# A transformer layer on one core: four changes of order at its seams

## The chip, the cores and the metric

The kernel runs on 1 core of a Trainium2 chip. A core has TensorE (PE, with its weight loads shown as PEld), VectorE (DVE), ScalarE (ACT), GpSimd (POOL) and SyncE (SP), which work side by side and wait for each other by semaphores. SP, ACT and POOL can also issue DMAs. The metric is the device time in microseconds (us); of the kernel before it is 1624.28 us, the median of 3 runs (1623.82 to 1624.45).

## The reference

Tokens x (2 sequences of 2048, width 256) go through one attention layer with 16 heads of 16 and one gated layer (hidden width 768), each followed by a sum and a layer norm. The attention has two kinds: DOT (ordinary causal softmax attention) and GEO, whose queries and keys are normalised exterior products ("lines") of four-vectors.

```python
q, k, v = split(x @ qkv_w + qkv_b)                       # 16 heads x 16
std = softmax(causal(q @ k.T * scale)) @ v               # DOT
w1, w2 = x_prev @ w1_write, x @ w2_write                 # (B, T, 16, 4) each
r1, r2 = x @ w1_read, x @ w2_read
L(p1, p2) = exterior(p1, p2) / max(norm, 1e-12)          # 6 components per head
geo = softmax(causal(L(r1, r2) @ (L(w1, w2) @ J6).T * inc_scale)) @ (x @ geo_w + geo_b)
g = mean(sigmoid(x @ gate_w + gate_b))
x = layernorm(x + ((1 - g) * std + g * geo) @ out_w + out_b)
x = layernorm(x + (silu(x @ wg.T) * (x @ wu.T)) @ wd.T)  # int weights / 127
```

## The kernel before

Three functions write one instruction stream per engine, in an order that is fixed by the code. A wait is a `wait_ge` on a semaphore that another engine's instruction raises, and an engine works through its stream strictly in that order.

`project` treats the 4096 tokens as 8 chunks of 512 columns (4 tiles of 128). PE makes for each tile the values (L663, into `mx` or `pv`) and the line points (L671, L674), for each chunk the query and key rows (L684, into `ex`), and it turns the finished lines of a chunk into rows (L696). DVE copies values to SBUF with their bias (`value_tile`, L821), and works the line chain: six products (L843, L845), `line` (L850), `sq` (L853), `sum6` (L856), `ss` (L862), reciprocal `rn` (L866) after ScalarE's root `nrm` (L753), then `lead` and `ln` (L868 to L879). Each of six blocks m of rows (m 0 to 3 queries and keys, 4 and 5 lines) is split into three bf16 parts: ACT writes the first (`row_in`, L732), DVE the difference (`first_rest`, L808 and L812), ACT the second (`second_part`, L738), POOL the third (L640). SP stores values (`store_v`, L532) and rows (`store_row`, L546) and loads the operands of attention item 0 (`load(i)`, L330) between the stores of the last three chunks. `load(6)` to `load(11)` are the keys of DOT. ACT's `row_in` of block m waits until the store of block m of the chunk before has landed (`s_st[m]`), and PE's turn of the lines waits for DVE's `first_rest(c, 2)`, which frees the PSUM bank.

Before its first value copy DVE prepares constants: it waits for five DMAs (`w_in` at 5 * 16, the weights `wqk` among them), scales `bqs` and `wqk` (L787 to L796), and only then copies. PE's third tile waits until the first tile's copy has freed its bank.

`attend` runs 16 items (a sequence and two heads). A prologue finds row maxima of item 0: PE makes score tiles into three banks of `mx` (L1155), DVE reduces them (L1323, L1326). `turn` transposes the maxima (L1189), DVE copies them to `mrow` (L1385), and `rows` puts them with 4 DMAs on SP's queue (L965) into the query operands; PE's first scores of an item (L1115) wait for all four (`m_in`). Then each item is scores (L1115, L1121), Exp on ACT (L1303), causal cuts on POOL (L1078), products with v (L1215).

`finish` works 8 chunks in rounds: PE makes gate and up products (L1614), turns the normalised tokens of the next chunk (`turn_normed`, L1569), two output products (L411), the down products (L1628), two more output products. DVE gates (L1780), adds (L419, L1743), normalises (L1766) and blends the two attention kinds (`mixed`, L394). POOL weighs the attention of later chunks (`weigh`, L404), a step that waits for loads. In round 0 DVE also inverts the denominators of the second sequence in eight pieces (L350), times the gates (L356), which SP stores and loads again for chunks 4 to 7. In front of round 0 stand the four output products of chunk 1 and the turn of chunk 0.

## Time and profile before

| | |
|---|---|
| median of 3 runs | 1624.28 us |
| profiled execution | 1624.12 us, span 1622.4 us |
| busy | PE 1583.6, ACT 1197.0, DVE 1057.4, POOL 342.0 us |
| project stage, PE | from 6.2 to 162.7 us |
| prologue of the attention | to 205.2 us |
| 16 items | 205.2 to 1333.4 us |
| last stage | to the end |

The span lies 1.7 us inside the execution's own time. In the rows below a timeline line is: start, duration, engine, line of the code, operation, output <- input, count of merged instructions, and in brackets how long the engine had been idle and what ended it. Merged instructions of one line can have short gaps between them. "SPq" is SP's DMA issue.

### The profile page before, as it was taken

How to read it: one execution, taken by the hardware profiler on the slowest of the kernel's cores; microseconds unless marked ns; L12 is line 12 of the kernel's file. 1: busy time of each engine (PE TensorE's matmuls, PEld its weight loads, DVE VectorE, ACT ScalarE, POOL GpSimd, SP SyncE). 2: the span in 40 equal slices, each digit the busy share in tenths (PEclk: the TensorE clock that was granted, in tenths of full speed). 3: DMA queues.
4: the chain of work that ended last, by engine and by line, in shares of the span. 5: the costliest groups of instructions: out<-in, count | busy, mean ns of one | idle time of the engine just before them, and what ended most of it. 6: DMA issues, size and time to landing. Idle time of an engine off the chain costs nothing.

```text
span 1622.4 us, 32093 instructions
## 1 busy us (share of the span) xinstructions
PE 1583.6 (98%) x11809; PEld 555.3 (34%) x11809; DVE 1057.4 (65%) x2584; ACT 1197.0 (74%) x1412; POOL 342.0 (21%) x525
## 2 busy tenths in 40 slices
PE   8999699999999999999999999999999999999998
PEld 4555122222222222222222222222222235566665
DVE  5888986767767676676776767676776424444433
ACT  2444189999999999999999999999999972121212
POOL 5444312211212112021211202211121252321000
PEclk9999589999999999999999999999999999999999
DMA  5888542312122021221312122121214023322000
GB/s 176 245 253 258 153 121 73 103 55 90 49 67 93 29 84 46 67 66 51 106 45 78 43 68 74 43 93 45 71 32 135 21 75 125 106 78 78 26 14 26
DMA packets 103616, 140.39 MB, mean 87 GB/s; under 512 B 14128, under 2 KB 72816, under 8 KB 101392
## 3 DMA queue, kind: packets, MB, share of 16 engines
q1 hardware_dynamic: 102240, 135.11, 26.8%
q0 software_dynamic: 624, 2.75, 0.6%
q8 instruction: 99, 1.62, 0.4%
q14 instruction: 77, 0.63, 0.1%
q10 hardware_dynamic: 576, 0.28, 0.1%
HBM read 81.96 MB, written 55.61 MB: 85 GB/s over the span
## 4 chain that ended last, share of the span: by engine, by line
PE 77%; ACT 8%; issue 8%; POOL 4%; DVE 2%; SPq 1%; DMA 0%; POOLq 0%; DVEq 0%; ACTq 0%
PE pv L1215 30%; PE ex L1121 14%; PE ex L1614 10%; PE ex L1115 10%; ACT prob L1303 8%; PE mx L1155 6%; POOL sp L640 3%; PE mx L1628 2%; PE pv L1628 2%; PE mx L411 1%; DVE mp L1326 1%; PE mx L1634 1%; PE pv L411 1%; PE pv L1634 1%; PE mx L1189 1%
## 5 line engine op out<-in xcount | busy, mean ns | idle before, releaser
L1303 ACT ACTIVATE prob<-ex 128x1024 f32<-128x1024 f32 (+1 forms) x1152 | 1053.8, 975 | 99.1 <-PE ex L1115 84.2
L1326 DVE TENSOR_REDUCE mp<-mx 128x1 f32<-128x512 f32 x768 | 492.8, 685 | 186.1 <-PE mx L1155 185.9
L1215 PE MATMUL pv<-prob,va 128*32 128x512 f32 (+3 forms) x5120 | 587.5, 540 | 1.6 <-POOL prob L1078 0.4
L1078 POOL TENSOR_SCALAR_AFFINE_SELECT prob<-prob 128x256 f32<-128x256 f32 (+1 forms) x384 | 185.1, 482 | 910.6 <-ACT prob L1303 906.4
L1121 PE MATMUL ex<-dq,dk 34*128 34x512 bf16 (+7 forms) x2560 | 335.2, 348 | 8.1 <-ACT prob L1303 2.2
L1323 DVE CUSTOM_DVE_ANT_0 dull<-mx,mask_qk 128x128 f32<-128x128 f32 (+3 forms) x512 | 223.4, 488 | 82.3 <-PE mx L1155 82.0
L1155 PE MATMUL mx<-dk,dq 64*128 64x512 bf16 (+3 forms) x1280 | 227.1, 356 | 7.6 <-DMA dk<-parts_dot 3.9
L1115 PE MATMUL ex<-gq,gk 38*128 38x512 bf16 (+3 forms) x1280 | 219.5, 355 | 0.0
L1115 PEld LDWEIGHTS ex<-gq,gk 38*128 38x128 bf16 x1280 | 56.5, 93 | 406.0 <-ACT prob L1303 364.0
L1215 PEld LDWEIGHTS pv<-prob,va 128*32 128x32 f32 x5120 | 108.3, 108 | 231.1 <-issue 183.9
L1702 ACT ACTIVATE sg<-ex 128x512 f32<-128x512 f32 x48 | 28.7, 597 | 204.8 <-PE ex L1614 204.7
L1121 PEld LDWEIGHTS ex<-dq,dk 64*128 64x128 bf16 (+1 forms) x2560 | 92.2, 94 | 167.0 <-ACT prob L1303 139.2
L1614 PE MATMUL ex<-y_t,wg_f 128*128 128x512 f32 x192 | 90.5, 594 | 1.1 <-ACT y_t L1685 1.1
L1614 PE MATMUL ex<-y_t,wu_f 128*128 128x512 f32 x192 | 90.2, 592 | 0.0
L640 POOL TENSOR_TENSOR sp<-d,sp 128x512 bf16<-128x512 f32 (+1 forms) x48 | 66.8, 1401 | 93.6 <-ACT sp L738 92.9
L1780 DVE SCALAR_TENSOR_TENSOR ht<-ex,sg 128x512 f32<-128x512 f32 x48 | 33.2, 691 | 75.2 <-ACT sg L1702 74.7
L1155 PEld LDWEIGHTS mx<-dk,dq 64*128 64x128 bf16 x1280 | 66.0, 96 | 41.5 <-DVE mp L1326 15.5
L1396 DVE COPY on<-pv 128x512 f32<-128x512 f32 x64 | 44.2, 690 | 39.4 <-PE pv L1215 37.3
L663 PE MATMUL mx<-wv,xc 128*128 128x512 f32 x128 | 61.9, 607 | 7.3 <-DMA wv<-in_w_v 6.2
L684 PE MATMUL ex<-xc,wqk 128*128 128x512 f32 x128 | 56.3, 592 | 0.0
L1614 PEld LDWEIGHTS ex<-y_t,wu_f 128*128 128x128 f32 x192 | 36.6, 191 | 45.8 <-issue 45.8
L1614 PEld LDWEIGHTS ex<-y_t,wg_f 128*128 128x128 f32 x192 | 36.4, 190 | 44.1 <-issue 41.5
(130 smaller groups left out, 953.9 us busy)
## 6 DMA issues: line engine op xcount, KB each, us to landing
values<-vn SPq DMA_DIRECT2D x32, 512.0 KB, 3.8
va<-values SPq DMA_DIRECT2D x16, 1024.0 KB, 4.9
raw<-on SPq DMA_DIRECT2D x64, 256.0 KB
parts_dot<-sp SPq DMA_DIRECT2D x32, 384.0 KB, 4.4
dq<-parts_dot SPq DMA_DIRECT2D x192, 64.0 KB, 3.0
dk<-parts_dot SPq DMA_DIRECT2D x192, 64.0 KB, 2.9
parts_geo<-sp SPq DMA_DIRECT2D x16, 288.0 KB, 4.0
gq<-parts_geo SPq DMA_DIRECT2D x192, 24.0 KB
```

The costliest lines, as they stand in the source:

```text
L640: g.tensor_tensor(out=sp3[m][0:n, SLOTS[m][2], :], in0=d32[m][0:n, :], in1=sp3[m][0:n, SLOTS[m][1], :], op=ALU.subtract).then_inc(p3_done, 1)
L663: last = pe.matmul(bank[0], xc[par][:, k, tok], wv[:, k, :], start=k == 0, stop=k == NK - 1)
L1078: g.affine_select(out=cut, in_=cut, compare_op=ALU.is_ge, fill=0.0, base=0, pattern=[[0, nb], [1, P]], channel_multiplier=-1).then_inc(mas ...
L1115: last = pe.matmul(ex[:, n % 2, a * CH + at:a * CH + at + w], k_set[rows, keys], q_set[rows, queries], start=True, stop=True)
L1121: last = pe.matmul(ex[:, n % 2, a * CH + at:a * CH + at + w], k_set[rows, part, keys], q_set[rows, part, queries], start=part == 0, stop=p ...
L1155: last[a] = pe.matmul(mx[:, RING.bank(it, i), at:at + w], q_set[rows, 0, qb * P:(qb + 1) * P], k_set[rows, 0, k0:k0 + w], start=True, stop ...
L1215: last = pe.matmul(pv[blk * VW:(blk + 1) * VW, CH - w:CH], sets[which]["v"][:, kb, blk * VW:(blk + 1) * VW], prob[UNIT_AT[s, j, kind] % NP ...
L1303: act.activation(prob[n % NPROB][:, :].rearrange("p (b c) -> p b c", b=2)[:, :, 0:w], ex[:, n % 2, :].rearrange("p (b c) -> p b c", b=2)[: ...
L1323: return v.tensor_tensor_reduce(out=scrap, in0=source, in1=mask_qk[:, CH - w:CH], scale=1.0, scalar=3 * MASKED, op0=ALU.add, op1=ALU.max, ...
L1326: return v.tensor_reduce(out=to, in_=source, axis=AX.X, op=ALU.max)
L1614: last = pe.matmul(pg[m % 2][:, i, :], w[:, k, m * P:(m + 1) * P], y_t[:, k, :], start=k == 0, stop=k == NK - 1)
L1628: last = pe.matmul(po[tt % 2][:, 0:D], ht[:, m, tt * P:(tt + 1) * P], wdf[:, m, :], start=m == 0, stop=m == NM - 1)
```

## The change

Four parts, each a change of order or of queue; no arithmetic changes.

1. **Value copies first.** ACT issues the load of `bv` first, on a semaphore of its own, and DVE makes the value copies of tiles 0 and 1 as soon as that load and the products are there, ahead of the constants. The wait for `bqs` on ACT moves behind the points of chunk 0.
2. **Line chain of the last chunk.** POOL writes the third parts of blocks 4 and 5 of chunk 6 only after the products of chunk 7 (a new wait). DVE does `first_rest` of blocks 0 and 1 while it waits for the root. SP issues `load(8)` and `load(9)` before the first row store of that chunk, not between the later ones.
3. **First rows on two queues.** Two of the four DMAs of item 0's first maxima go through ACT's queue.
4. **Start of the last stage.** PE turns chunk 0 between the second and the third output product of chunk 1. DVE inverts the eight pieces at m = 2 and 3 (four each) and multiplies by the gates at m = 4, ahead of the blend.

```diff
@@ project, sync
             for tt in range(TT):
                 store_v(NC - 1, tt)
+                if tt == 0:
+                    load(8)
+                    load(9)
                 store_row(NC - 2, tt)
-                load(8 + tt)
+                if tt in (1, 2):
+                    load(9 + tt)
@@ project, gpsimd
+            for c in (NC - 2, NC - 1):
+                for m in range(NR):
+                    if c == NC - 2 and m == 4:
+                        g.wait_ge(dve, (NC - 1) * LINKS + 5)
+                    third_part(c, m)
@@ project, scalar
+            act.dma_start(bv[:, :], b_v.partition_broadcast(P)).then_inc(bv_in, 16)
             act.dma_start(bqk[:, :], b_qk).then_inc(w_in, 16)
-            act.dma_start(bv[:, :], b_v.partition_broadcast(P)).then_inc(w_in, 16)
...
-            act.wait_ge(dve, 2)
...
+                if head:
+                    act.wait_ge(dve, 2)
                 for m in range(4):
                     row_in(c, m, head)
@@ project, vector
-            v.wait_ge(w_in, 5 * 16)
+            v.wait_ge(bv_in, 16)
+            for tt in range(2):
+                value_tile(0, tt, True)
+            v.wait_ge(w_in, 4 * 16)
...
                 if more:
                     value_tile(c + 1, 0, False)
+                else:
+                    for m in range(2):
+                        first_rest(c, m, False)
                 v.wait_ge(nrm_ready, c + 1)
...
-            for m in range(4):
+            for m in range(2, 4):
                 first_rest(NC - 1, m, False)
@@ attend, sync and scalar
-            rows(0, EARLY, sets[0])
+            rows(0, EARLY, sets[0], (0,))
...
+            act.wait_ge(mrow_ready[EARLY], 1)
+            n = PART_BLOCKS[EARLY]
+            for kind in (GEO, DOT):
+                at = (2 * kind + 1) * 2 * n
+                act.dma_start(row_place(sets[0], kind, 1, slice(0, n * P)), mrow[EARLY][at:at + 2 * n, :])\
+                   .then_inc(m_in[EARLY], 16)
@@ finish, tensor
-            out_chunk(1, 1, False, True)
+            out_second(range(2))
             turn_normed(0, 0, True)
+            out_second(range(2, TT))
@@ finish, vector
-                    if m >= 2 and isinstance(c, int) and c == 0:
-                        for i in range(2 * (m - 2), 2 * (m - 1)):
+                    if m in (2, 3) and isinstance(c, int) and c == 0:
+                        for i in range(4 * (m - 2), 4 * (m - 1)):
                             inverse_piece(v, 1, i, late)
-                        if m == NM - 1:
-                            inverse_gated(v, 1, late)
+                    if m == 4 and isinstance(c, int) and c == 0:
+                        inverse_gated(v, 1, late)
```

DVE at the head of the program, before the change (`vn` are the value copies):

```order
L787 TENSOR_SCALAR bqs<-bqk 128x2
L788 COPY bqs<-bqk 128x2
L789 TENSOR_REDUCE most<-incb 128x1
L791 TENSOR_SCALAR wqk<-wqk 128x2x256
L793 TENSOR_SCALAR signed<-incb 128x16 x6
L796 TENSOR_SCALAR wide<-most 128x1
L821 TENSOR_TENSOR vn<-mx,bv 128x32x16 x4
```

and with it:

```order
L803 TENSOR_TENSOR vn<-mx,bv 128x32x16 x2
L815 TENSOR_SCALAR bqs<-bqk 128x2
L816 COPY bqs<-bqk 128x2
L817 TENSOR_REDUCE most<-incb 128x1
L819 TENSOR_SCALAR wqk<-wqk 128x2x256
L821 TENSOR_SCALAR signed<-incb 128x16 x6
L824 TENSOR_SCALAR wide<-most 128x1
L803 TENSOR_TENSOR vn<-mx,bv 128x32x16 x2
```

Two of the four copies now stand ahead of the constants. DVE at the end of chunk 7, with the change (`d_0` to `d_3` are the `first_rest` of blocks 0 to 3, which all four stood behind `ln` before):

```order
L879 TENSOR_SCALAR ss<-sum 128x128
L836 SCALAR_TENSOR_TENSOR d_0<-ex,bqs,sp_0 128x512
L836 SCALAR_TENSOR_TENSOR d_1<-ex,bqs,sp_1 128x512
L886 RECIPROCAL rn<-nrm 128x128
L888 TENSOR_TENSOR lead<-line,rn 128x384
L894 TENSOR_TENSOR ln<-line,rn 128x4x96
L899 TENSOR_TENSOR ln<-lead,signed 128x4x16x6
L836 SCALAR_TENSOR_TENSOR d_2<-ex,bqs,sp_2 128x512
L836 SCALAR_TENSOR_TENSOR d_3<-ex,bqs,sp_3 128x512
```

Two differences moved into the wait between `ss` and `rn`. PE at the start of the last stage, with the change (`wo` products are the output products; L1598 is the turn):

```order
L411 MATMUL mx<-wo,gq 128x256 x2
L411 MATMUL pv<-wo,gq 128x256 x2
L1598 MATMUL mx<-ident,y 128x128 x8
L411 MATMUL mx<-wo,gq 128x256 x2
L411 MATMUL pv<-wo,gq 128x256 x2
L1640 MATMUL ex<-y_t,wg_f 128x512 x2
```

Before, the eight turns stood directly ahead of the first gate product.

## Rows read from the trace of the kernel before

**Rows 1.** the page, part 2: granted clock of TensorE in 40 slices, tenths of full speed.

```profile
PEclk9999589999999999999999999999999999999999
```

**Rows 2.** timeline of the first chunk: start us, us, engine, line, op, count, [idle before <-releaser].

```profile
11.03 1.59 DVE L787 TENSOR_SCALAR bqs<-bqk 128x2 f32<-128x2 f32 x1 [7.91 <-DMA wqk<-in_w_qk]
...
13.33 2.05 DVE L821 TENSOR_TENSOR vn<-mx,bv 128x512 f32<-128x512 f32 x2
...
14.85 0.30 PEld L663 LDWEIGHTS mx<-wv,xc 128*128 128x128 f32 x2 [1.44 <-DVE vn L821]
14.85 1.99 PE L663 MATMUL mx<-wv,xc 128*128 128x512 f32 x4 [1.12 <-DVE vn L821]
```

**Rows 3.** timeline, DVE alone, line chain of the last chunk.

```profile
159.38 1.34 DVE L843 TENSOR_TENSOR prod_a<-gs 128x128 f32<-128x128 f32 x1
160.63 1.36 DVE L845 TENSOR_TENSOR prod_b<-gs 128x128 f32<-128x128 f32 x1
...
166.38 0.95 DVE L866 RECIPROCAL rn<-nrm 128x128 f32<-128x128 f32 x1 [1.15 <-ACT nrm L753]
...
168.78 2.72 DVE L808 SCALAR_TENSOR_TENSOR d<-ex,bqs,sp 128x512 f32<-128x512 f32 x4
```

**Rows 4.** groups by shape, DVE, 100 to 130 us: count, busy us, mean ns, idle.

```profile
L843 DVE TENSOR_TENSOR prod_a<-gs 128x128 f32<-128x128 f32 x2 | 0.7, 368 | 0.0
```

**Rows 5.** timeline, SP's queue, last chunk: stores.

```profile
146.79 0.40 SPq L532 DMA_DIRECT2D values<-vn  x1
151.74 0.40 SPq L546 DMA_DIRECT2D parts_dot<-sp  x1
...
161.19 0.51 SPq L546 DMA_DIRECT2D parts_dot<-sp  x1
```

**Rows 6.** timeline, ACT, last chunk.

```profile
165.46 0.69 ACT L732 ACTIVATE sp<-ex,bqs 128x512 bf16<-128x512 f32 x1 [2.79 <-DMA parts_dot<-sp]
```

**Rows 7.** timeline, POOL, third parts of line rows, beside DVE and alone.

```profile
157.80 3.94 POOL L640 TENSOR_TENSOR sp<-d,sp 96x512 bf16<-96x512 f32 x2 [0.70 <-ACT sp L738]
...
176.44 2.26 POOL L640 TENSOR_TENSOR sp<-d,sp 96x512 bf16<-96x512 f32 x2 [1.67 <-ACT sp L738]
```

**Rows 8.** timeline, start of the first attention item.

```profile
205.20 0.13 PEld L1115 LDWEIGHTS ex<-gq,gk 38*128 38x128 bf16 x2
...
211.38 1.93 PE L1215 MATMUL pv<-prob,va 128*32 128x512 f32 x8
...
218.36 1.07 PE L1215 MATMUL pv<-prob,va 128*32 128x512 f32 x8
```

**Rows 9.** timeline, from the attention to the last stage.

```profile
1334.34 1.38 DVE L1766 TENSOR_SCALAR y<-sums,mean_var,rstd 128x256 f32<-128x256 f32 x4
...
1338.07 1.04 PE L1569 MATMUL mx<-ident,y 128*128 128x128 f32 x8
...
1340.21 1.98 PE L1614 MATMUL ex<-y_t,wg_f 128*128 128x512 f32 x4 [1.11 <-ACT y_t L1685]
```

**Rows 10.** timeline, DVE alone, round 0 of the last stage.

```profile
1358.32 0.69 DVE L1780 SCALAR_TENSOR_TENSOR ht<-ex,sg 128x512 f32<-128x512 f32 x1 [1.87 <-ACT sg L1702]
1358.92 0.95 DVE L350 RECIPROCAL den<-den 128x64 f32<-128x64 f32 x2
1359.80 2.08 DVE L394 TENSOR_TENSOR mix<-att 128x1024 f32<-128x1024 f32 x1
```

**Rows 11.** timeline, POOL alone, round 0.

```profile
1359.53 6.38 POOL L404 TENSOR_TENSOR va<-va,dq 128x512 f32<-128x512 f32 x4 [20.94 <-DMA dq<-rden]
```

**Rows 12.** timeline, PE, round 0.

```profile
1360.92 1.04 PE L1569 MATMUL mx<-ident,y 128*128 128x128 f32 x8
...
1365.26 2.83 PE L1628 MATMUL mx<-wd_f,ht 128*128 128x256 f32 x12 [1.34 <-DVE sums L419]
```

**Rows 13.** timeline, PE alone, round 1.

```profile
1398.30 1.04 PE L1569 MATMUL mx<-ident,y 128*128 128x128 f32 x8
...
1400.90 2.75 PE L1628 MATMUL mx<-wd_f,ht 128*128 128x256 f32 x12
```

More of the change, by code:

```diff
@@ L512, in project @@
         wl_in = sem("wl_in")
+        bv_in = sem("bv_in")
         id_ready = sem("id_ready")
@@ L781, in vector, with value_tile @@
         def vector(v):
+            def value_tile(c, tt, head):
+                v.wait_ge(nv_ready, c * TT + tt + 1)
+                if not head:
+                    v.wait_ge(v_st[tt], c * 16)
+                v.tensor_tensor(out=vn[tt][:, :, 0:DH],
+                                in0=pn[tt % 2][0].rearrange("p (h d) -> p h d", d=DH),
+                                in1=bv[:, :].rearrange("p (h d) -> p h d", d=DH),
+                                op=ALU.add).then_inc(v_out, 1)
             for i in range(TT):
@@ L828, in chunk @@
                 for tt in range(TT):
-                    if head or tt:
+                    if tt >= 2 if head else tt:
                         value_tile(c, tt, head)
@@ L938, in attend, with row_place @@
         gate_bank = RING.bank(0, RING.place["turn", LATE] + 1)
+        def row_place(to, kind, a, cols):
+            if kind == GEO:
+                return to["geo"][0][HALF * a + GEO_ROWS:HALF * a + GEO_FULL, cols].rearrange("p (k t) -> p k t", t=P)
+            at = HALF * a + DOT_MINOR
+            return to["dot"][0][at:at + 2, 1, cols].rearrange("p (k t) -> p k t", t=P)
         def sync(q):
@@ L952, in store, with rows @@
                             on[qt % 2][:, :]).then_inc(on_st[qt % 2], 16)
-            def rows(it, part, to):
+            def rows(it, part, to, heads=range(2)):
                 q.wait_ge(mrow_ready[part], it + 1)
@@ L959, in rows @@
                 cols = slice(first, first + n * P)
-                for a in range(2):
-                    geo = to["geo"][0][HALF * a + GEO_ROWS:HALF * a + GEO_FULL, cols]
-                    dot = to["dot"][0][HALF * a + DOT_MINOR:HALF * a + DOT_MINOR + 2, 1, cols]
-                    for kind, dst in ((GEO, geo), (DOT, dot)):
+                for a in heads:
+                    for kind in (GEO, DOT):
                         at = (2 * kind + a) * 2 * n
-                        q.dma_start(dst.rearrange("p (k t) -> p k t", t=P),
-                                    mrow[part][at:at + 2 * n, :])\
+                        q.dma_start(row_place(to, kind, a, cols), mrow[part][at:at + 2 * n, :])\
                          .then_inc(m_in[part], 16)
@@ L1578, in turn_normed, with out_second @@
                 transposes(y[par]).then_inc(y_turned, 1)
-            def out_chunk(c, par, head, second):
-                pe.wait_ge(mix_ready, c + 1)
-                for tt in range(TT):
+            def out_second(tts):
+                pe.wait_ge(mix_ready, 2)
+                for tt in tts:
                     if tt >= 2:
-                        pe.wait_ge(sums_ready[FIRST], c * TT + tt - 1)
-                    elif second:
-                        pe.wait_ge(sums_ready[FIRST], c * TT)
+                        pe.wait_ge(sums_ready[FIRST], TT + tt - 1)
+                    else:
+                        pe.wait_ge(sums_ready[FIRST], TT)
                         if tt == 1:
                             pe.wait_ge(late["on_ready"], ITEMS * NQT)
-                    elif not head:
-                        pe.wait_ge(sums_ready[SECOND], (c - 2) * TT + tt + 3)
-                    first_product(pe, tt, po[tt % 2][:, 0:D], mix_t[par], wo, late)
+                    first_product(pe, tt, po[tt % 2][:, 0:D], mix_t[1], wo, late)
             def out_part(c, par, tts):
```

21 lines of the change are left out of this document (8 added, 13 removed).

## The prediction, as it was put on record

> **What bounds the kernel now.** I read the page's slices first, then the timelines of the two seams and of the start, then the chain of waits. PE is busy 98% of the span, and inside the three stages it hardly waits, so time can be won only where PE stands still: while the first copies are made, between projection and attention, and where the last stage begins. The reader is to see three things.
>
> At the start DVE waits 7.91 us for its weights, then prepares constants, and its first two value copies start at 13.33; PE's third tile begins at 14.85 after 1.12 us of idle matmuls and 1.44 us of idle weight loads, both put down to that copy [rows 2]. From there PE has no gap until it ends the projection at 162.7.
>
> Between projection and attention the chain runs through DVE. In the last chunk the chain of products, length, root and reciprocal reaches `rn` at 166.38 after 1.15 us of waiting for the root, and the four differences start at 168.78 and take 2.72 [rows 3]: they end at 171.50. DVE then reduces score tiles almost without a gap to the end of the prologue, so that what makes the differences end earlier makes all that follows start earlier. PE runs at half its clock here (the slice with a 5, [rows 1]), which costs nothing while DVE sets the pace.
>
> At the last seam PE turns chunk 0 at 1338.07 and its first gate product starts at 1340.21, 1.11 us of it idle [rows 9]. In round 0, 4.34 us lie between the turn (1360.92) and the down products (1365.26) [rows 12]; in round 1 the same groups take 2.60 (1398.30 to 1400.90) [rows 13].
>
> **Part 1, value copies first.** The product of tile 0 is finished before PE begins tile 1, so the copy has a whole tile's time, and the third tile's bank is free before PE gets to it. PE's idle goes: 1.12 by its matmuls, 1.44 less the usual 0.24 issue gap by its weight loads. I take 1.2. It costs: `bv` goes 0.4 us earlier onto the DMA engines, where it meets the first weights; at worst all of that, so the term lies between 0.8 and 1.3. Queued behind the second copy are now the constants, `wqk` above all. L787 takes 1.59 for two columns [rows 2], so something held it, and I allow two such waits from 13.3: 16.5 at the latest. PE wants the scaled weights behind its fourth tile, later than 13.6 + 2 x 1.99 = 17.6, since each tile has line points as well. Value tiles 2 and 3 go behind them, and no bank of theirs is wanted before chunk 1. Cost 0. PE has no gap up to 162.7, so 1.2 reaches the end of the projection: **-1.2**.
>
> **Part 2, the line chain.** Three edits meet in one place, so I follow time through them, each 1.2 earlier first.
> - The two 128x128 products take 1.34 and 1.36 [rows 3], where the same shape takes 0.368 when POOL is elsewhere [rows 4]: 1.95 lost to POOL's two line thirds, which take 3.94 beside DVE and 2.26 alone [rows 7]. The new wait puts POOL's pair behind the products, beside `line` and `sq`. So the 1.95 is not saved but moved: each of POOL's two can stop one DVE operation for about 0.97 (half of 1.95), or none if it falls beside the sum, which reads one tensor. Ends: 0 and 1.95 saved. I take the middle, 0.97, as `line` starts with POOL and the second POOL operation should meet the sum.
> - `ss` ended at 166.38 - 1.15 = 165.23. Now 165.23 - 1.2 - 0.97 = 163.06. Two differences follow (2.72 / 4 = 0.68 each): DVE is ready for `rn` at 164.4.
> - The root stands behind ACT's `row_in` of block 3, which began at 165.46 after 2.79 us of waiting for the store of the same block [rows 6], issued at 161.19 [rows 5]: 4.27 to land. SP idles between 147.2 and 151.74 [rows 5], and loads 8 and 9 go there. Behind the first row store one load fewer stands (9.45 us from first to last store now, about 8.4 with one load's 1.1 less). The first store moves to 150.5, the last to 158.9, and it lands at 163.2; I add 0.3 for DMAs that are near their bandwidth: 163.5. The root follows 0.58 later and takes 0.34: 164.4. Both sides meet there.
> - `rn` at 164.4 instead of 166.38; from there to the next difference 2.40 as before, then two of 0.68: the end at 168.2 instead of 171.50. **-3.3 in all, of which -2.1 belongs to part 2.** If POOL costs the whole 1.95, or the store lands no earlier than the head's shift, `rn` is at 165.3 and part 2 gives 1.2; if both go best, `rn` is at 163.7 and it gives 2.8.
>
> Behind POOL's new wait are the thirds of chunk 7 and SP's stores of the line rows with 24 small loads behind them. These are wanted by item 0 at 205, and SP came to these stores last anyway; the wait costs them nothing that reaches PE.
>
> The Trainium skill ("SBUF — State Buffer", section "SBUF: two separate sides") says that a VectorE operation with two SBUF inputs and a GpSimd operation that reads SBUF exclude each other for a whole instruction. The trace agrees: products (both inputs in SBUF) are slowed by 0.97, and the rule speaks against this part, since `line` and `sq` are of that kind and the sum is not. By the rule the sum lies within the same two ends.
>
> **Part 3, two queues.** The first scores' weights load at 205.20 with no idle before them, directly behind a score tile that waited for DVE [rows 8]. The fourth DMA is not what they wait for. Two issues taken off SP let its next loads start some 1.3 us earlier, and ACT is idle there. **0**; at best 0.1.
>
> **Part 4, start of the last stage.** DVE ends the normalised tokens at 1334.34 + 1.38 = 1335.72 [rows 9]. The turn can start at 1335.75, and turn plus two products take what three such groups take in round 1, 2.60 [rows 13]: the gate product starts at 1338.35. ACT's copy of the turned tokens needs 2.14 from the start of the turn (1338.07 to 1340.21), so it is there at 1337.89, hidden by the two products. 1340.21 - 1338.35: **-1.85** (between 1.0 and 1.9: the third product also waits for a sum that DVE makes right behind the tokens).
>
> In round 0 the blend takes 2.08 [rows 10] because POOL starts weighing at 1359.53 [rows 11], with the fourth pair of pieces and the gate product behind it, and the down products wait 1.34 us for a sum that DVE reaches late [rows 12]. Before the gated product of m = 4, DVE idled 1.87 with two pieces in front, and two pieces take 0.95 [rows 10]: four pieces fit. So the work at m = 4 starts at 1358.3 - 1.85 = 1356.5, the gated product ends 0.7 later, the gate multiplication (512 columns) takes at most half of the blend's 2.08 for 1024, and the blend, without its stop of 0.9, runs from 1358.2 to 1359.4, ahead of POOL, whose start hangs on DMAs that do not move with PE. The sum is on time and 4.34 becomes 2.60: **-1.75**. If POOL still catches the blend, up to 0.9 of that is lost; if the denominators (loaded on SP's own time) are late for DVE, up to 1.8.
>
> **Sum.** 1.2 + 2.1 + 0 + 1.85 + 1.75 = 6.9. The profiled execution took 1624.12, so 1617.2; it lies 0.16 under the median, so **1617.4**. The bounds of the terms give 3.0 to 7.8, hence 1616.5 to 1621.3.
>
> **Rivals.**
> - *The first seam gives nothing.* The DMAs of the last projection chunks are what sets it: then stores land when their bytes are through, `rn` waits for the block-3 store at its old time, and 1.2 and 2.1 both vanish. For: ACT waits 2.79 for just that store. Against: PE itself never waits, and DMAs begin earlier too. Time 1624.3 - 3.6 = 1620.7.
> - *Round 0 gives nothing*, by late denominators or by POOL catching the blend: 1617.4 + 1.75 = 1619.1. For: POOL starts only 0.1 us behind my end of the blend. Against: with the pieces gone from m = 5 DVE has room even then.
> - *The clock.* The granted clock falls to 1.2 GHz in the gap behind the projection and is 2.4 GHz again only in item 0 [rows 1]. At the low level the products of one step take 1.93, at the high one 1.07 [rows 8], so in item 0 each us that the low level lasts longer costs about 0.45. If it comes back at the old instant though the item starts 3.3 earlier, 1.5 is lost: 1618.9. Slower than before only if it stays low 15 us longer than now behind the item's start (15 x 0.45 = 6.8), and from 23 us on by over 0.2%: some 1628. Nothing in the trace speaks for that; PE's gap behind the projection grows by less than 2 us. The Trainium skill ("TensorE: Matmul & The Clock Gate", section "What's actually happening") also has two levels, reached by idling and by sustained work; the trace agrees on the levels.
> - *The change doesn't do what it says*: SP's two early loads hold the first row store. They have 4.5 us of idle queue for what takes 2.2 to 5; at worst 0.5 late, inside the range.
>
> **How the numbers follow.** Forecast 56% (1616.3 to 1618.5). First seam nothing 12%, round 0 nothing 13%, clock at the old instant 7%, up to 2 us better than the forecast by an earlier clock 4%, first seam and round 0 both nothing 5% (1622.5), slower by the clock 3%. The range holds the forecast and each single loss: 1615.2 to 1620.9. Within 0.2% (3.2 us, about what a measurement of this kernel can tell from no change) fall the double loss and a quarter of the first rival, whose time lies 0.4 from that line: 8%. Slower 3%, faster 89%.
>
> **What would show it.** Right: PE's third tile near 13.6 without idle; 128x128 products at 0.37, and one of `line` and `sq` at 1.9; `rn` 2 us earlier; ACT's wait before block 3 shorter; first gate product within 2.7 of the turn's start; turn to down products 2.6 in round 0, and a blend of 1.2. Wrong: PE idle inside the projection, both of `line` and `sq` at 1.9, a wait of DVE for the denominators, or a low clock longer than 9 us behind item 0's first scores.

## The result, and the profile after

The changed kernel took 1620.05 us (median of 11 runs, 1618.93 to 1621.11) against 1624.80 (11 runs) for the kernel before on the same chip: ratio 0.9969, 95% interval 0.9961 to 0.9977. The forecast was 1617.4 with a range of 1615.2 to 1620.9: faster, as said, by 4.75 us and not by 6.9. (The kernel before has a median 0.52 higher here than in the 3 runs that the forecast started from.) The profiled execution of the changed kernel took 1620.05 with a span of 1618.3, 4.1 less than before. Three clock readings of the two timelines split this 4.1 (us from the span's start):

| | before | after | difference |
|---|---|---|---|
| first scores of item 0 | 205.23 | 205.22 | -0.01 |
| from there to the first output product of the last stage | 1128.16 | 1127.59 | -0.57 |
| from there to the end of the span | 289.01 | 285.49 | -3.52 |

**The last stage gave what was forecast.** Timeline, TensorE, last seam, after:

```profile
1335.19 1.09 PE L1598 MATMUL mx<-ident,y 128*128 128x128 f32 x8 [0.31 <-DVE y L1793]
...
1337.85 1.88 PE L1640 MATMUL ex<-y_t,wg_f 128*128 128x512 f32 x4
```

Turn to gate product is 2.66 us (before 2.14, but with two products ahead of the turn that now follow it), and from the stage's first output product (1332.81, before 1333.39) to the gate product 5.04 instead of 6.82: -1.78. Round 0, all engines:

```profile
1356.45 0.68 DVE L356 TENSOR_TENSOR den<-den,den_gate 128x512 f32<-128x512 f32 x1
...
1357.05 1.22 DVE L394 TENSOR_TENSOR mix<-att 128x1024 f32<-128x1024 f32 x1
...
1358.45 1.04 PE L1598 MATMUL mx<-ident,y 128*128 128x128 f32 x8
...
1361.08 4.94 POOL L404 TENSOR_TENSOR va<-va,dq 128x512 f32<-128x512 f32 x4 [23.06 <-DMA dq<-rden]
...
1361.39 2.83 PE L1654 MATMUL mx<-wd_f,ht 128*128 128x256 f32 x12 [0.18 <-DVE sums L419]
```

The blend takes 1.22 instead of the 2.08 of [rows 10], GpSimd's four weighings come behind it and take 4.94 instead of 6.38 [rows 11], and the turn is followed by the down products after 2.94 instead of 4.34 [rows 12]: -1.40. Another 0.11 lies between the gate product and the turn, and 0.20 between the down products and the turn of round 1. The blend's shorter time is not what the 1.40 came from: in three later executions with the old order (e1_head, e3_chain, e11_memset_later) the blend takes 1.16, not stopped by GpSimd, and TensorE still waits 1.87 or 1.88 for the sum. What stood ahead of the sum there, and no longer does, are the last two pieces and the multiplication by the gates (0.95 and 1.73; in the kernel before 0.95 and 1.40).

**The first seam gave nothing.** Timeline after, last chunk of the projection, all engines:

```profile
159.12 0.37 DVE L860 TENSOR_TENSOR prod_a<-gs 128x128 f32<-128x128 f32 x1
...
159.87 3.76 POOL L644 TENSOR_TENSOR sp<-d,sp 96x512 bf16<-96x512 f32 x2 [3.05 <-DVE prod_b L862]
159.95 0.63 SPq L547 DMA_DIRECT2D parts_dot<-sp  x1
...
160.82 1.80 DVE L870 TENSOR_TENSOR sq<-line 128x768 f32<-128x768 f32 x1
...
163.78 1.40 DVE L836 SCALAR_TENSOR_TENSOR d<-ex,bqs,sp 128x512 f32<-128x512 f32 x2
...
165.23 0.69 ACT L744 ACTIVATE sp<-ex,bqs 128x512 bf16<-128x512 f32 x1 [3.58 <-DVE d L836]
165.82 0.30 ACT L765 ACTIVATE nrm<-ss 128x128 f32<-128x128 f32 x1
...
166.15 0.95 DVE L886 RECIPROCAL rn<-nrm 128x128 f32<-128x128 f32 x1 [0.96 <-ACT nrm L765]
...
166.71 2.58 POOL L644 TENSOR_TENSOR sp<-d,sp 128x512 bf16<-128x512 f32 x2 [3.08 <-ACT sp L750]
167.14 1.14 DVE L888 TENSOR_TENSOR lead<-line,rn 128x384 f32<-128x384 f32 x1
168.20 1.50 DVE L894 TENSOR_TENSOR ln<-line,rn 128x384 f32<-128x384 f32 x1
...
170.10 1.40 DVE L836 SCALAR_TENSOR_TENSOR d<-ex,bqs,sp 128x512 f32<-128x512 f32 x2
```

To be seen, against [rows 3, 5 to 7]: the 128x128 products are back at 0.37, but GpSimd's line thirds (159.87, 3.76) now stop `sq`, 1.80 instead of 0.96. The store of block 3 is issued at 159.95, 1.24 earlier, yet ScalarE begins `row_in` of that block at 165.23, only 0.23 earlier: 5.28 us from issue instead of 4.27. (The row names `d` as what ended this wait. In the code this instruction waits for TensorE's rows, for the differences of the chunk before, long done, and for the store; e3_chain's row of the same wait names the store.) `rn` waits 0.96 for the root. And then comes what the prediction had not seen: the two differences of blocks 0 and 1, now ahead of `rn`, release ScalarE's second parts (166.02) and through them GpSimd's thirds of chunk 7 at 166.71, which stop `lead` (1.14 instead of 0.56) and `ln` (1.50 instead of 0.55). The last difference ends at 171.49; before it was 171.50.

**The head.** Timeline after, VectorE and TensorE:

```profile
10.15 0.69 DVE L803 TENSOR_TENSOR vn<-mx,bv 128x512 f32<-128x512 f32 x1 [7.03 <-PE mx L677]
...
11.81 1.88 PE L677 MATMUL mx<-wv,xc 128*128 128x512 f32 x4
...
14.55 2.04 DVE L819 TENSOR_SCALAR wqk<-wqk 128x512 f32<-128x512 f32 x1
14.68 1.88 PE L677 MATMUL mx<-wv,xc 128*128 128x512 f32 x4
```

The third tile (14.68) follows the second without the idle 1.12 of [rows 2], but it begins only 0.17 earlier, because the second tile begins at 11.81 (before 10.70): the first tile and its line points took 5.58 us from 6.23.

**The low clock.** Windows of before and then of after (us; busy of PE, PEld, DVE, ACT, POOL; granted clock; DMA share; GB/s):

```profile
212.00:213.00 1.00, 1.00 (x8) 0.00 (x0) 0.72 (x1) 0.30 (x1) 0.61 (x2) 0.50 0.17 57
213.00:214.00 1.00, 1.00 (x8) 0.29 (x6) 0.00 (x0) 0.10 (x1) 0.10 (x1) 0.50 0.41 107
```

```profile
212.00:213.00 1.00, 1.00 (x8) 0.00 (x0) 0.69 (x1) 0.28 (x1) 0.61 (x2) 0.53 0.25 70
213.00:214.00 1.00, 1.00 (x12) 0.31 (x8) 0.23 (x1) 0.45 (x1) 0.09 (x1) 1.00 0.32 90
```

The low level (1.2 GHz, 0.50 in the row) ends 1.1 us sooner (212.95 instead of 214.09) behind the same start of item 0. At the prediction's 0.45 us per us of low level [rows 8] that is an estimated 0.5 of the 0.57.

### The profile page after: what moved, and what is told of

Read it like the earlier page. It is cut to its first block, busy times and chain, and to the rows that moved or that the text cites. A ratio compares the mean times of both kernels' runs of the same rounds, so it can differ in the third digit from the quotient of the medians.

```text
span 1618.3 us, 32075 instructions
## 1 busy us (share of the span) xinstructions
PE 1582.8 (98%) x11809; PEld 554.5 (34%) x11809; DVE 1056.0 (65%) x2584; ACT 1196.8 (74%) x1412; POOL 341.5 (21%) x525
## 4 chain that ended last, share of the span: by engine, by line
PE 86%; ACT 9%; DVE 2%; issue 2%; DMA 0%; POOL 0%; DVEq 0%; SPq 0%; ACTq 0%; POOLq 0%
PE pv L1238 29%; PE ex L1144 14%; PE ex L1640 10%; PE ex L1138 10%; ACT prob L1326 9%; PE mx L1178 6%; PE mx L677 4%; PE ex L698 3%; PE mx L1654 2%; PE pv L1654 2%; PE mx L411 1%; DVE mp L1355 1%; PE mx L688 1%; PE pv L688 1%; PE mx L1660 1%
## 5 line engine op out<-in xcount | busy, mean ns | idle before, releaser
L750 ACT ACTIVATE sp<-d 128x512 bf16<-128x512 f32 (+1 forms) x48 | 29.9, 630 | 29.0 <-DVE d L836 24.4
```

## The experiments

Each was timed in turns with the kernel before on the same chip; kernels with the same time in the third column shared them. Two medians of five runs can differ by some 0.5 us or more without a cause, so most verdicts rest on clock readings. The column that carries them is the **distance** from the fourth tile's first value product (the head ends there; from it to the second chunk's first product every profile shows 9.74 or 9.75) to the first scores of item 0: it holds the first seam and the prologue behind it. It repeats well: 187.40 to 187.53 in the four kernels without part 2, 185.07 to 185.09 in the three with the root moved and no later edit of the seam. Where the root waits for the store it varies by 0.5 (187.15 and 187.67; 185.46 to 185.95).

| kernel | median us (runs) | before us | ratio, 95% | 4th tile | item 0 | distance |
|---|---|---|---|---|---|---|
| before | | | | 17.82 | 205.23 | 187.41 |
| changed | 1620.05 (11) | 1624.80 | 0.9969 [0.9961, 0.9977] | 17.55 | 205.22 | 187.67 |
| e1_head | 1624.62 (11) | 1623.85 | 1.0002 [0.9993, 1.0011] | 18.19 | 205.62 | 187.43 |
| e2_end | 1620.11 (8) | 1623.85 | 0.9975 [0.9965, 0.9986] | 17.85 | 205.25 | 187.40 |
| e3_chain | 1623.58 (11) | 1623.85 | 0.9998 [0.9989, 1.0007] | 18.23 | 205.38 | 187.15 |
| e4_guard | 1618.35 (5) | 1623.85 | 0.9966 [0.9952, 0.9979] | 16.73 | 202.43 | 185.70 |
| e5_root | 1618.12 (5) | 1624.38 | 0.9963 [0.9950, 0.9977] | 16.56 | 201.65 | 185.09 |
| e6_warm | 1617.68 (5) | 1624.38 | 0.9958 [0.9945, 0.9972] | 17.42 | 202.49 | 185.07 |
| e7_nohead | 1617.31 (5) | 1624.38 | 0.9960 [0.9946, 0.9973] | 16.21 | 201.67 | 185.46 |
| e8_onequeue | 1618.12 (5) | 1624.38 | 0.9963 [0.9949, 0.9976] | 17.05 | 203.00 | 185.95 |
| e9_after_sq | 1617.27 (5) | 1623.94 | 0.9962 [0.9949, 0.9976] | 16.93 | 201.51 | 184.58 |
| e10_warm2 | 1616.55 (5) | 1623.94 | 0.9952 [0.9938, 0.9965] | 15.34 | 200.41 | 185.07 |
| e11_memset_later | 1623.61 (11) | 1623.94 | 0.9997 [0.9988, 1.0006] | 17.73 | 205.26 | 187.53 |
| e12_all | 1615.75 (5) | 1623.70 | 0.9949 [0.9935, 0.9962] | 15.38 | 199.93 | 184.55 |

### One part at a time: e1_head, e2_end, e3_chain

The kernel before, with one part of the diff and nothing else:

```
@@ e1_head: vector, scalar
+            v.wait_ge(bv_in, 16)
+            for tt in range(2):
+                value_tile(0, tt, True)
@@ e2_end: tensor and the pieces of the denominators in vector
-            out_chunk(1, 1, False, True)
+            out_second(range(2))
             turn_normed(0, 0, True)
+            out_second(range(2, TT))
@@ e3_chain: vector, with the new wait of gpsimd and the loads of sync
+                    for m in range(2):
+                        first_rest(c, m, False)
                 v.wait_ge(nrm_ready, c + 1)
```

e1_head: 

> Part 1 alone. Theory A (PE's gap before its third tile closes and carries through the gapless projection, and the differences of the last chunk move with it): 1.2 us faster, third tile near 13.6. Theory B (the first seam is set by the landing of the block-3 store, which the DMA engines' load fixes): third tile earlier by up to 1.2, PE's projection ends earlier, but the differences still end near 171.4 and the total moves by less than 0.4. A third cause for little: PE's first matmuls take twice as long for longer, as in the profile with all four parts (the second tile began at 11.81 instead of 10.70).

e2_end: 

> Part 4 alone. Theory A: turn to first gate product and turn to down products as in the profile with all parts, 1.8 + 1.4 + 0.3 of pieces around them = 3.5 us faster. Rival: part 4 needs the other parts' earlier stores and gives under 2.5.

e3_chain: 

> Part 2 alone. Theory B (store of block 3 lands when its bytes are through, and POOL's early thirds stop lead and ln for 0.6 and 0.95 us): differences end within 0.5 of 171.5, total within 0.5 of before. Theory A (chain): 2.1 faster.

Part 4 alone has the changed kernel's whole gain within the intervals (0.9975 and 0.9969), with the same 5.04. Part 1 alone and part 2 alone measure as no change. In e1_head the second tile begins at 12.25 and the third, without a gap, at 15.32, later than the 14.85 of the kernel before; this is the third cause that its expectation named. Part 2's chain in its own run reads as in the changed kernel: `sq` 1.79, `rn` 166.31, `lead` 1.14, `ln` 1.50; distance 187.15, so 0.26 gained against before, where the changed kernel lost 0.26: zero within what two executions differ.

### The collision behind rn: e4_guard

```
@@ gpsimd, last two chunks
+                    if c == NC - 1 and m == 0:
+                        g.wait_ge(ln_ready, NC * LN_WRITES)
                     third_part(c, m)
```

> All four parts, and POOL's third parts of chunk 7 wait until ln is written. Theory (POOL's two early thirds at 166.7 are what stops lead and ln): lead 0.56 and ln 0.55 again, differences end 1.5 us earlier, total 1.5 faster than the changed kernel, about 1618.5. Rival (something else slows them, or the prologue does not follow the differences): no difference from the changed kernel, 1620.

GpSimd waits for the last write of `ln` before its thirds of chunk 7. Timeline, e4_guard:

```profile
160.01 1.79 DVE L872 TENSOR_TENSOR sq<-line 128x768 f32<-128x768 f32 x1
...
164.53 0.95 DVE L888 RECIPROCAL rn<-nrm 128x128 f32<-128x128 f32 x1 [0.16 <-ACT nrm L767]
165.52 0.56 DVE L890 TENSOR_TENSOR lead<-line,rn 128x384 f32<-128x384 f32 x1
...
166.00 0.55 DVE L896 TENSOR_TENSOR ln<-line,rn 128x384 f32<-128x384 f32 x1
...
166.93 1.41 DVE L838 SCALAR_TENSOR_TENSOR d<-ex,bqs,sp 128x512 f32<-128x512 f32 x2
167.10 4.50 POOL L644 TENSOR_TENSOR sp<-d,sp 128x512 bf16<-128x512 f32 x4 [4.28 <-DVE ln L901]
...
194.57 1.80 POOL L444 MEMSET gk<- 32x2048 bf16 x1
...
195.87 0.53 DVE L1394 CAST high<-top 128x24 bf16<-128x24 f32 x1
```

`lead` and `ln` are back at 0.56 and 0.55, the thirds start at 167.10 behind them, `rn` waits 0.16. The distance falls from 187.67 to 185.70 and the median from 1620.05 to 1618.35 (other chip; ratios 0.9969 and 0.9966, whose intervals overlap; e2_end, on the same chip, has 1620.11). From the fourth tile to the third of the four differences the gain is 2.35 (150.20 instead of 152.55): the two stops give 0.58 + 0.95 = 1.53, and `rn`'s shorter wait 0.80, as the store landed in 4.65 (issue 158.97, ScalarE 163.62) and not 5.28. The kernel before has 152.28 here, so part 2 with the guard is worth 2.08, what was forecast for it: the edit that moves the differences ahead of `rn` had undone what the rest of part 2 won.

0.38 of this is lost again in the prologue. In eleven of the fourteen profiles the third difference lies 35.12 to 35.14 ahead of item 0's first scores; here it is 35.50. The last two rows show 0.35 of it: VectorE's cast of the maxima, 0.18 in those eleven, takes 0.53 and ends 0.03 behind a GpSimd memset of the next operand set. e9_after_sq and e12_all, below, meet that memset too (0.52 and 0.41; 35.40 and 35.36).

### The root ahead of the fourth prescaling: e5_root

```
@@ scalar, chunk(), last chunk only
                 for m in range(4):
+                    if last and m == 3:
+                        lengths(c)
                     row_in(c, m, head)
-                lengths(c)
+                if not last:
+                    lengths(c)
```

> The changed kernel with the two waits that hold GpSimd's thirds of the last chunk, and with ScalarE's root (nrm) placed ahead of its fourth prescaling (row_in of block 3) in the last chunk. In the run with the waits alone the root started at 164.20 behind that prescaling, which began at 163.62, when the store of block 3's rows had landed; the reciprocal rn waited only 0.16 for the root, because VectorE had two differences (162.97, 2.8 us) ahead of it. Theory (after the waits, the differences d ahead of rn set the chain, not the store): moving the root gives at most 0.2 us, so first scores of item 0 within 0.3 of 202.4 plus what the head of that execution differs, and a time of 1618.2 to 1618.6. Rival (the store still ends the chain, as it does in the changed kernel, where rn waits 0.96 for nrm): rn about 1 us earlier and a time near 1617.4.

This is e4_guard with the root moved. Timeline, e5_root, ScalarE's root and VectorE's `rn`:

```profile
162.92 0.31 ACT L767 ACTIVATE nrm<-ss 128x128 f32<-128x128 f32 x1 [2.23 <-DVE ss L885]
...
164.12 0.94 DVE L892 RECIPROCAL rn<-nrm 128x128 f32<-128x128 f32 x1
```

The root no longer hangs on the store, and `rn` follows the two differences with no wait. The distance fell by 0.61, but 0.36 of this is the memset that e4_guard had met in the prologue. From the fourth tile to the third difference it is 149.95 instead of 150.20: 0.25, the theory's 0.2. Where the store lands late, the edit is worth more: e7_nohead and e8_onequeue, the same seam with the root in its old place, have 150.33 and 150.83, and e5_root, e6_warm and e10_warm2 all 149.94 or 149.95.

### Part 1 and part 3 undone: e7_nohead, e8_onequeue

e4_guard with part 1, or with part 3, put back as before. The core of the two edits:

```
@@ vector, e7_nohead (value_tile also back in its old place, bv behind bqk)
-            v.wait_ge(bv_in, 16)
-            for tt in range(2):
-                value_tile(0, tt, True)
-            v.wait_ge(w_in, 4 * 16)
+            v.wait_ge(w_in, 5 * 16)
@@ sync, e8_onequeue (the two transfers on ScalarE's queue taken out)
-            rows(0, EARLY, sets[0], (0,))
+            rows(0, EARLY, sets[0])
```

e7_nohead: 

> The kernel with the two waits on GpSimd, without part 1 of the change (value copies back behind the scaling of the biases, bv behind bqk on ScalarE's queue). It prices part 1 with the other parts in. Theory (part 1 gives 1.1 us in the executions whose clock rises early and 0 to 0.7 in the others): 0.4 to 1.1 above the run with the waits, 1618.8 to 1619.4. Rival 1 (part 1 gives nothing, as the run of part 1 alone had it, 1624.62 against 1623.85): 1618.3. Rival 2 (part 1 costs time): under 1618.

e8_onequeue: 

> The kernel with the two waits on GpSimd, without part 3 of the change: item 0's four row transfers all on the sync queue again. Theory (the scores of item 0 follow VectorE's maxima of the tile before, not the row transfers, which land before them; so part 3 is worth 0): 1618.35 within 0.5, and first scores of item 0 no later than in the run with the waits for the same head. Rival (with the chain of the last chunk 2.8 us earlier the rows now end last): item 0's first scores 0.6 to 0.9 later behind a DMA, and a time near 1619.1.

Without part 1 the median is 1617.31, 1.04 under e4_guard (other chip) with spreads of 1 to 2 us in each. The theory, 0.4 to 1.1 above e4_guard, failed: part 1 gives nothing that shows here, and the rival that it costs time isn't excluded. Part 3: 1618.12 against 1618.35; from the third difference to item 0's first scores 35.12, as in the kernels with two queues. Part 3 is worth 0, as forecast.

### What holds the head: e11_memset_later

```
@@ gpsimd, kernel before
+            g.wait_ge(v_out, 2)
             for i in range(2):
                 fix_rows(g, sets[i], fixed, i * FIXES)
```

> The kernel before, with one edit: GpSimd's eight memsets of 1.80 us on the operand sets, which fill 3.4 to 18.4 in every profile, start only when the first two value copies are done (GpSimd waits for v_out 2 ahead of them). It tests what held the head of the kernel before: there VectorE's scaling (L787 to L791) was issued at 11.03 and ended at 12.81, and the value copies came at 13.33, 1.12 us late for TensorE's third tile; in the run without part 1 the data of the scaling had landed by 10.52, ahead of a memset that began at 10.79, and the same instructions ended at 11.17 and TensorE had no gap. Theory (VectorE's small operations on SBUF wait out GpSimd's memset): the scaling from about 10.8 takes 0.5 us, signed 0.5, values at 11.8, no gap before the third tile, whose start is 5.73 behind the second's to the fourth's; part 1's gain without part 1, up to 1.1 us, 1623.0 to 1624.0 against 1624.4 and 1623.85. Rival (the scaling waits for its own data, not for GpSimd): the scaling still ends at 12.6 to 12.8 and the gap stays.

Timeline of the kernel before, then of e11_memset_later:

```profile
10.79 1.80 POOL L442 MEMSET dk<- 2x2048 bf16 x1
...
11.26 1.63 DVE L791 TENSOR_SCALAR wqk<-wqk 128x512 f32<-128x512 f32 x1
```

```profile
10.83 0.42 DVE L792 TENSOR_SCALAR wqk<-wqk 128x512 f32<-128x512 f32 x1
11.16 0.56 DVE L794 TENSOR_SCALAR signed<-incb 128x16 f32<-128x16 f32 x6
...
11.69 0.68 DVE L822 TENSOR_TENSOR vn<-mx,bv 128x512 f32<-128x512 f32 x1
...
14.73 1.80 POOL L442 MEMSET dk<- 2x2048 bf16 x1 [11.42 <-DVE vn L822]
```

Before, VectorE's scaling of 128x512 begins at 11.26 and ends at 12.89, beside a memset that ends at 12.59; with the memsets moved behind the value copies it takes 0.42 and `signed` 0.56 (before 1.93), and the first copy comes at 11.69 instead of 13.33. In e7_nohead the data landed by 10.52, ahead of the memset of 10.79, and the same scaling took 0.42 with the memsets where they were. In e2_end they had landed by 10.72, the first small operation took 0.17, and the next, begun at 10.80, took 1.86 beside the memset of 10.81: it was not the data that held VectorE. So the gap that part 1 removes was VectorE waiting out a memset that it met by a few tenths of a us. And the third tile had no gap in e11_memset_later either, yet the fourth tile began at 17.73 as before: the second tile came late, at 12.00. Part 2 alone shows the same with an untouched head, timeline, TensorE, e3_chain:

```profile
12.38 1.99 PE L676 MATMUL mx<-wv,xc 128*128 128x512 f32 x4
...
15.36 1.88 PE L676 MATMUL mx<-wv,xc 128*128 128x512 f32 x4
```

No gap, and no gain: the late second tile had used the gap up.

### The slow first tile: e6_warm and e10_warm2

```
@@ tensor, e10_warm2 (e6_warm: range(4))
+            pe.wait_ge(id_ready, 4)
+            for i in range(2):
+                pe.matmul(pr[0][:, :], ident[:, :], mask_qk[:, :], start=True, stop=True)
             token_tiles(0, 0, 1, True)
```

Both are e5_root with products on constants ahead of the first tile.

e6_warm: 

> As the run with the root moved, plus four matmuls of 128x512 on constants (the identity by the mask, into a bank that is overwritten later) that TensorE runs from about 2.4 us on, before its first data land at 6.2 to 6.6. They add nothing to the output. In the profiles so far TensorE's first tile went at half rate until 9.5 to 9.9 in three executions (before, the run of part 4 alone, the run with the waits) and until about 11 to 12 in the other three (changed kernel, part 1 alone, part 2 alone). The second chunk's first value product then began at 27.56, 27.59 and 26.48 in the first group (26.48 with part 1 in it) and at 27.29, 27.93 and 27.97 in the second. Theory (the gain of part 1 is lost to the late rise of the clock, which comes some time after TensorE becomes busy): with TensorE busy from 2.4 us the first real tile runs at full rate, the second chunk's first value product begins near 25.5, and the time is about 1 us under the run with the root moved alone, near 1617.3. Rival (the rise comes at a moment of its own, whatever TensorE did before it, or the data are the bound at the head): the first tile stays at half rate, or waits for data, and the time is that of the run with the root moved, within 0.4.

e10_warm2: 

> As the run with the four extra matmuls at the start, with two. There four of them filled 2.33 to 8.98 (0.83 us for each of their eight passes), past the landing of the first data near 6.4; the first real tile then began at 8.82 at full rate (1.88), and the second at 11.68. Two of them end near 5.7, before the data land. Theory (the first tile's 3.4 to 3.8 us against 1.88 for every later one are the low clock alone, and TensorE's earlier work brings the rise forward): first tile from 6.4 in 1.9 to 2.8 us, second tile at 9.3 to 10.2 against 10.83 with the root moved alone, and a time 0.6 to 1.5 lower, 1616.6 to 1617.5. Rival 1 (the first tile is held by its data, whose halves land over that stretch): it takes 3.4 to 3.8 as before, second tile at 10.8 or later, 1618.1. Rival 2 (the rise comes only after about so much work as in the run with four): first tile 3.4 to 3.8 and 1618.1, with the four products at even distances of some 0.85.

In every profile without extra products the first tile's four value passes took 3.42 to 3.78 us, twice the 1.88 of all later tiles, and the second tile began at 10.48 to 12.38. With four extra products TensorE was busy with them until 8.98, past the landing of the data, and the second tile began at 11.68, the second chunk's first product at 27.16 and not near 25.5: nothing won in the profile, as the two effects cancel. With two, timeline, TensorE, e10_warm2:

```profile
2.32 3.78 PE L718 MATMUL ex<-mask_qk,ident 128*128 128x512 f32 x4 [2.32 <-POOL mask_qk L629]
6.44 2.17 PE L679 MATMUL mx<-wv,xc 128*128 128x512 f32 x4 [0.34 <-DMA wv<-in_w_v]
...
9.60 1.88 PE L679 MATMUL mx<-wv,xc 128*128 128x512 f32 x4
```

The extra products, listed as four passes, take 3.78; the first real tile takes 2.17 and the second starts at 9.60, 1.2 to 1.7 before the versions with part 1, the guard and no extra products (10.83, 11.00, 11.19, 11.31). The data were there, so rival 1 falls; the first tile was slow because TensorE had not worked before it. Time 1616.55 on another chip than e5_root, 1.57 under it, of which 0.44 is the difference of the kernel before on the two chips; item 0's first scores lie 1.24 earlier.

The granted clock reads 1.00 from 6 to 14 us in the profiles of before, after and the first four experiments, in the slow stretch too. That reading is empty: the list of clock levels in each trace begins later, with the full level, and the view shows 1.00 where the list has nothing. It begins at 9.29 us in before, 11.56 in after, 12.66 in e1_head, 8.31 in e6_warm and 6.20 in e10_warm2. The passes change there: in before they start 0.85 us apart from 7.24 to 8.94, and 0.43 apart in the second tile; in e10_warm2 the extra ones are 0.85 apart from the second on and the first tile's already 0.43 to 0.53. So the slow first tile is TensorE at its lower level. The Trainium skill ("TensorE: Matmul & The Clock Gate", section "What's actually happening") has the array start at the lower level and rise after sustained work; the passes agree with it (3.78 against 1.88).

### The line thirds behind sq, and all together: e9_after_sq, e12_all

e9_after_sq is e5_root with this edit; e12_all adds the two extra products to it.

```
@@ gpsimd
-                        g.wait_ge(dve, (NC - 1) * LINKS + 5)
+                        g.wait_ge(dve, (NC - 1) * LINKS + 7)
```

e9_after_sq: 

> The kernel with the two waits on GpSimd and the root moved (1618.12), and the earlier of the two waits set two links later: GpSimd starts the line thirds of chunk 6 once VectorE has squared the line products (sq) instead of once it has formed them. Theory (a VectorE operation on SBUF operands and a GpSimd operation exclude each other, and the line thirds are what makes sq 1.79 instead of 0.96 us): sq 0.96, everything behind it up to rn 0.8 earlier; but the second line third now lies beside rn, lead and ln, which take 0.5 to 0.9 more in sum, so 0 to 0.4 earlier at item 0's first scores measured from the fourth tile's first value product (185.09 in the run with the root moved), and 1617.8 to 1618.2. Rival (sq is slow for a reason of its own): sq stays at 1.8, lead and ln at 0.56, and the distance stays at 185.1. Rival 2 (SP's geo stores behind the later thirds hold the loads of item 0): the distance grows by 1 or more, and 1619 or above.

Timeline, e9_after_sq:

```profile
160.21 0.96 DVE L876 TENSOR_TENSOR sq<-line 128x768 f32<-128x768 f32 x1
...
161.25 2.27 POOL L644 TENSOR_TENSOR sp<-d,sp 96x512 bf16<-96x512 f32 x2 [5.05 <-DVE sq L876]
```

`sq` is back at 0.96 and the pair takes 2.27, as alone in [rows 7], not 3.76; neither `rn`, `lead` nor `ln` is touched (0.94, 0.56, 0.55), since the pair is through at 163.52, where the theory had it beside them. Up to the third difference 0.77 is gained (149.18 instead of 149.95), and the prologue, where the cast meets the memset, gives 0.27 back: the distance falls by 0.51. The Trainium skill ("SBUF — State Buffer", section "SBUF: two separate sides") has the two exclude each other for a whole instruction; the trace agrees (1.79 and 0.96 for `sq`).

e12_all: 

> The changed kernel with all that the runs found: the two waits on GpSimd (the line thirds of chunk 6 behind sq, the thirds of chunk 7 behind ln), the root ahead of the fourth prescaling in the last chunk, and two extra matmuls at the start. Theory (the three add up, since they lie in different places of one chain): from the fourth tile's first value product to item 0's first scores 184.6, as in the run with the later line thirds, with that product at 15.4 if the data land near 6.4, so item 0's scores near 200.0 and 1616.55 less 0.5, 1616.1 with 0.5 either side. Rival (something else than this chain is late once it is 5 us earlier than in the changed kernel, the loads of item 0 above all): item 0's scores not before 200.4, and 1616.6 or more.

e12_all's first scores, timeline, TensorE:

```profile
199.93 0.93 PE L1147 MATMUL ex<-gq,gk 38*128 38x512 bf16 x2
```

1615.75, the fastest version, 0.9949 of the kernel before [0.9935, 0.9962]; the distance is that of e9_after_sq (184.55), so the gains add up to the seam. Behind it some is given back: from item 0's scores to the last stage 1128.83 us, where the kernel before has 1128.16. The low clock lasts until about 210.3 there, 10.4 us behind the first scores, where before it was 8.9.

## Why the prediction was right in sign and 2.65 us too low

- **Part 4, -3.6 forecast, -3.52 measured.** -1.85 became -1.78. -1.75 became -1.40: turn to down products is 2.94, not 2.60, with 0.18 of waiting for a sum; 0.11 and 0.20 came around it instead. The feared collision of GpSimd and blend didn't come: the blend ended at 1358.27, not at 1359.4, ahead even of GpSimd's old start at 1359.53. The prediction gave the blend's stop a part in the late sum; the three executions in which the stop was missing waited longer and not less. These three (e1_head, e3_chain, e11_memset_later) wait about 1.87 there, not 1.34, and take 289.4 to 290.0 from its first product to the end, while all with part 4 take 285.4 to 285.5: against those it is worth 3.9 to 4.5.
- **Part 2, -2.1 forecast, 0 measured: the step that failed.** "`rn` at 164.4 instead of 166.38; from there to the next difference 2.40 as before." The differences were to end at 168.2 and ended at 171.49. Of these 3.3 us, 1.55 lie behind `rn`: not 2.40 but 3.95 (166.15 to 170.10). The differences put ahead of `rn` set off ScalarE and GpSimd, and GpSimd stops `lead` and `ln` for 1.53. e4_guard gives it back: 1.97 in the distance. I had followed what waits behind the new wait of GpSimd and not what the moved differences release. The other 1.75 had built up at `rn`: the fourth tile came 0.93 later than forecast (part 1), and the store took 5.28 to land, not the 4.27 + 0.3 I allowed, 0.71 more. `sq` lost 0.84 where I took 0.97, which was right. With e5_root and e9_after_sq on top the distance ends at 184.58, 2.8 under before: the size that I had given as the best case, but reached with three edits that the change doesn't have.
- **The store's 4.27 was not a constant.** From issue to ScalarE's `row_in` it is 4.16 to 4.33 in the four kernels with the old order, where the first store of line rows is issued 3 us behind it; 4.55 to 5.35 in the eight with part 2, where that store follows after 1.9 to 2.1; and 4.31 and 4.37 in e9_after_sq and e12_all, where it follows after 3.1 to 3.2. No run moved that store by itself, so the cause is likely and not shown.
- **Part 1, -1.2 forecast, about 0 measured.** The mechanism (copies early, no gap) is right, and the gap is gone. But the gap was also the slack that took up a slow first tile. In six profiles with part 1 and without extra products the fourth tile begins at 16.56, 16.73, 16.93, 17.05, 17.55 and 18.19; in five without it (e11_memset_later among them) at 16.21, 17.73, 17.82, 17.85 and 18.23. The means are 17.17 and 17.57; the difference, 0.4, is less than the spread. The moment at which the clock rises orders them: with part 1 it is 9.34, 9.68, 10.08, 10.26, 11.56 and 12.66, in the order of the six starts above. With an early rise (9.3 to 9.7) part 1 has 16.56 and 16.73 where the kernel before and e2_end have 17.82 and 17.85, the forecast gain of 1.1 to 1.3; with a late one (11.6 to 12.7) it has 17.55 and 18.19 against 17.73 and 18.23, nothing. e7_nohead (rise at 9.55) is the exception: its data came before the memset, it had no gap to lose, and 16.21 is the earliest start of all these. These are single executions, and the medians show no gain.
- **The rival "the first seam gives nothing"** (1620.7, 12%) is the one that came (1620.05), by another mechanism than I gave it. The store is a part of it, but the larger part was the collision, and the store does move with its issue (in e1_head it was issued 0.50 later than before and ended ScalarE's wait 0.39 later). That the time fell into the stated range is in part luck: the range had room for the loss of one whole seam, and the seam was lost by a cause that it did not name.
- **Part 3, 0: right** (e8_onequeue).
- **The clock.** It came back 1.1 us earlier in the changed kernel with an unmoved item 0, -0.57, which no term of mine had. When the start does move, part is given back (e12_all), as the clock rival has it, but 0.7 us for a start 5.3 earlier.
- **Left open:** whether part 1 costs something. e7_nohead says 1.0 in the median (other chip), e1_head 0.8, both within the spread.

## What to carry to other kernels

Before you move an operation ahead to fill a wait, follow what it releases on the other engines, not only what it delays on its own: here GpSimd's thirds, set off 3.6 us earlier than before, stopped a VectorE chain for 1.53 us, longer than the wait of 1.15 that was filled. Find the engine's free slots and gate the loose work into them. Check the chain again once it has moved: an earlier VectorE can meet other GpSimd work, as the cast met the memset. A gap on TensorE may be the slack of something that varies from run to run; look at a second and third execution before you book it as a gain.

## What the runs showed of the hardware

- A GpSimd memset, which reads nothing, also holds VectorE's scaling from SBUF to SBUF: 1.63 beside it, 0.42 without; and its small cast from f32 to bf16: 0.53, 0.18 without. Copies out of PSUM with a bias in SBUF go at 0.69 beside the same memsets.
- TensorE's first tile after the launch takes twice as long as the later ones. The granted clock reads 1.00 there only because the trace's list of levels begins later, between 5.53 and 12.66 us, with the rise to the full level; two matmuls on constants ahead of it bring 1.2 to 1.7 us at the second tile.
- The same 384 KB store takes 4.16 to 5.35 us to land in fourteen executions, longer where the next large store is issued 2 and not 3 us behind it.
